# AdaLN block: the attention stage as two loops, one over the attention products and one over the low-rank products

**Profiler page.** One profiled execution on the slowest core, in us unless ns is written; L12 is line 12 of the kernel. 1 busy time (PEld: TensorE's weight loads), 2 busy tenths in 40 slices (PEclk: granted clock), 3 DMA queues, 4 the chain that ended last, 5 costly groups with the idle time before them and its releaser, 6 DMA issues.

```text
span 1254.8 us, 15132 instructions
## 1 busy us (share of the span) xinstructions
PE 1170.9 (93%) x5866; PEld 958.8 (76%) x5866; DVE 595.4 (47%) x967; ACT 432.7 (34%) x697; POOL 409.0 (33%) x347
## 2 busy tenths in 40 slices
PE   2886977999997889999999999999999999999998
PEld 2654757888886668888888888888888888888886
DVE  5324547767665543453443444434434444344343
ACT  0124044555663155323322422431332332332231
POOL 1005644555765346732303113113122132130210
PEclk9988887999999889999999999999999999999999
DMA  9887824665666453332113104014014013112101
GB/s 346 310 322 259 327 99 171 236 217 196 229 231 225 152 186 102 136 132 103 68 43 125 57 23 156 1 67 168 1 67 128 40 68 118 51 68 84 51 1 67
DMA packets 55963, 170.39 MB, mean 136 GB/s; under 512 B 5696, under 2 KB 10304, under 8 KB 53824
## 3 DMA queue, kind: packets, MB, share of 16 engines
q1 hardware_dynamic: 55600, 168.54, 37.6%
q10 hardware_dynamic: 272, 0.56, 0.1%
HBM read 127.03 MB, written 42.04 MB: 135 GB/s over the span
## 4 chain that ended last, share of the span: by engine, by line
PE 86%; DVE 5%; DMA 3%; ACT 2%; POOL 2%; issue 1%; SPq 1%; ACTq 0%; DVEq 0%; POOLq 0%
PE bank L552 23%; PE bank L554 23%; PE bank L553 23%; PE bank L712 6%; PE bank L618 4%; PE bank L567 2%; PE bank L587 2%; DVE nrm L1181 1%; DMA w2t_sb<-in_w2t 1%; POOL xr L1481 1%; PE bank L701 1%; ACT h_hi L957 1%; DVE h_lo L1288 1%; DMA xs<-in_wmod 1%; POOL g L1475 1%
## 5 line engine op out<-in xcount | busy, mean ns | idle before, releaser
L1399 DVE SCALAR_TENSOR_TENSOR act<-bank,b_sb,act 128x512 f32<-128x512 f32 (+1 forms) x176 | 132.0, 750 | 375.0 <-PE bank L554 357.8
L1107 ACT ACTIVATE act<-bank,b_sb 128x512 f32<-128x512 f32 (+1 forms) x176 | 121.3, 690 | 501.1 <-PE bank L554 486.4
L552 PE MATMUL bank<-pt,v_hi 128*128 128x512 f32 x688 | 269.7, 392 | 4.2 <-DVE act L1399 4.2
L553 PE MATMUL bank<-pt,v_hi 128*128 128x512 f32 x688 | 268.7, 391 | 0.0
L554 PE MATMUL bank<-pt,v_lo 128*128 128x512 f32 x688 | 268.6, 390 | 0.0
L1571 POOL TENSOR_TENSOR x2t<-gbb_bc,x2t 128x512 f32<-128x512 f32 x64 | 86.5, 1374 | 250.6 <-DMA x2t<-x_dram 250.6
L1409 DVE TENSOR_TENSOR act_lo<-act,act_hi 128x512 fp32r<-128x512 f32 (+1 forms) x176 | 162.2, 922 | 0.9
L552 PEld LDWEIGHTS bank<-pt,v_hi 128*128 128x128 f32 x688 | 129.7, 188 | 34.0 <-DVE act L1399 7.2
L554 PEld LDWEIGHTS bank<-pt,v_lo 128*128 128x128 f32 x688 | 129.7, 189 | 27.2
L553 PEld LDWEIGHTS bank<-pt,v_hi 128*128 128x128 f32 x688 | 129.7, 189 | 26.9
L1288 DVE SCALAR_TENSOR_TENSOR h_lo<-bank,now,h_hi 128x512 fp32r<-128x512 f32 x128 | 90.6, 738 | 101.9 <-ACT h_hi L957 101.7
(11 more groups left out here) (133 smaller groups left out, 1668.3 us busy)
## 6 DMA issues: line engine op xcount, KB each, us to landing
wm_sb<-in_wmod SPq DMA_DIRECT2D x8, 2048.0 KB, 15.4
xr<-in_x SPq DMA_DIRECT2D x32, 512.0 KB, 5.9
x_dram<-xr SPq DMA_DIRECT2D x32, 512.0 KB, 4.1
x2t<-x_dram SPq DMA_DIRECT2D x32, 512.0 KB, 4.1
out<-x2t SPq DMA_DIRECT2D x32, 512.0 KB, 4.9
xs<-in_x SPq DMA_DIRECT2D x7, 2048.0 KB, 8.4
pt_dram<-pt_st SPq DMA_DIRECT2D x8, 1024.0 KB, 8.6
pt<-pt_dram SPq DMA_DIRECT2D x8, 1024.0 KB, 5.8
```

The lines of the kernel that those rows point to most:

```text
L552: nc.tensor.matmul(acc, s_hi, m_hi, start=start, stop=False)
L553: nc.tensor.matmul(acc, s_hi, m_lo, start=False, stop=False)
L1107: nc.scalar.activation(act[0:w, j % 2, :], bank[0:w, j % 2, :], ACT.Silu, bias=b1_sb[0:w, i, 0:1]).then_inc(silu_done, 1)
L1399: nc.vector.scalar_tensor_tensor(act[0:w, j % 2, :], up, b1_sb[0:w, i, 1:2], act[0:w, j % 2, :], ALU.add, ALU.mult).then_inc(act_done, 1)
```

**Starting point.**

- median of three runs: 1253.78 us
- the profiled execution, its own time: 1256.64 us
- its span in the trace: 1254.8 us
- TensorE (PE) busy: 1170.9 us, 93%
- VectorE (DVE) busy: 595.4 us, 47%
- ScalarE (ACT) busy: 432.7 us, 34%
- GpSimd (POOL) busy: 409.0 us, 33%
- mean granted TensorE clock: 0.973 of full speed

**Computes.**

```python
def _L0_attn_ref(x, w1, w2, b2, sparse_mask):
    attn = jnp.einsum('ds,td->st', w1, w2) * sparse_mask      # 1024 x 1024, a band
    y = jnp.einsum('bds,st->bdt', x, attn) + b2
    return jax.nn.gelu(y, approximate=False)

def _L0_ffn_ref(x, U1, V1, U2, V2, b1, b2):
    P = jnp.einsum('bsh,hr->bsr', x, U1)
    H = jnp.einsum('bsr,rf->bsf', P, V1) + b1
    gate, up = (H[..., :INTER], H[..., INTER:])
    act = jax.nn.silu(gate) * up
    Z = jnp.einsum('bsi,ir->bsr', act, U2)
    return jnp.einsum('bsr,rh->bsh', Z, V2) + b2

mod = (_silu(L0_c) @ L0_wmod).reshape(8, 6, 1, -1)
sa, ca, ga, sb, cb, gb = (mod[:, i] for i in range(6))
# ga, gb: kept in sign, at least 0.25 in size
h = _layernorm(x) * (1 + ca) + sa
x = x + ga * _L0_attn_ref(h, ...)
h = _layernorm(x) * (1 + cb) + sb
x = x + gb * _L0_ffn_ref(h, ...)
```

**Patch.** The attention stage becomes two loops. The first goes through all tiles with norm, transposes, `y`, gelu, gate and sum; the x tile stays on the chip in one of three buffers (`xs0`, `xs1`, `xs2`) until the sum is stored, so x is loaded once. The second loop goes through all tiles again: it loads the stored sum from DRAM, normalises it, transposes it and forms P. Both loops write their split blocks into one ring of twelve (`h_hi`, `h_lo`), where before each kind had its own eight, and use three PSUM banks for the transposes, where before it was two; the first two tiles use two. The four banks of `y` are used by token block, and P alternates between two pairs of them. The gelu result has four half-width places. The `wmod` chunks from the seventh on are loaded and multiplied one for each tile. In the first tile the transposes, `y` and the modulation are interleaved. Two of eight additions of a tile, and the rest of the U1 split, move from GpSimd to VectorE; all norms are done by ScalarE in half-width pieces. The gate row of the first tile is spread over the partitions by TensorE, where before it went through DRAM. The feed-forward stage keeps its instructions.

```diff
-            xs = buf(p1, "xs", [P, TT, D])
-            h1_hi = buf(p1, "h1_hi", [P, FB, TOK], F32R)
-            h1_lo = buf(p1, "h1_lo", [P, FB, TOK], F32R)
-            xr = buf(p1, "xr", [P, TT, D])
-            nrm = buf(p1, "nrm", [P, TT, D])
-            g = buf(p1, "g", [P, 2, D])
...
-            h2_hi = buf(p1, "h2_hi", [P, FB, TOK], F32R)
-            h2_lo = buf(p1, "h2_lo", [P, FB, TOK], F32R)
...
+        RING = 12
...
+        (xs0, xs2, nrm, pt_st), WM_AT = tiles_from(
+            PT_AT, ("xs0", [P, TT, D]), ("xs2", [P, TT, D]), ("nrm", [P, TT, D]), ("pt_st", [P, 2, RB, TOK], F32R))
+        xs = [xs0, xs1, xs2]
...
-        WM_PLACE = [0, 1, 2, 3] + [0, 1] * (NCHUNK // 2 - 3) + [2, 2]
+        WM_PLACE = [0, 1, 2, 0, 2] + [0] * (NCHUNK - 5)
+        lent = {1: nrm, 2: xs2}
...
+        def turn_bank(i):
+            return 4 + i % 2 if i < 2 * FB else 4 + (i - 2 * FB) % 3
...
+        def source(t):
+
+            return xs[t % 3] if t < NB else xs[0 if t % 2 else 2]
...
+        POOL_ADDS = [u for u in range(8) if u % TT < TT - 1]
...
+            wm_load(0)
+            wm_load(1)
+            sp.wait_ge(dense_past, 1)
+            wm_load(2)
+            sp.wait_ge(mod_mm, 1)
+            wm_load(3)
+            sp.wait_ge(mod_mm, 3)
+            wm_load(4)
+            sp.wait_ge(mod_mm, 4)
+            wm_load(5)
             sp.wait_ge(attn_mm, FB)
-            sp.wait_ge(dense_past, 1)
-            for q in range(2, 6):
-                wm_load(q)
-            sp.wait_ge(mod_mm, 3)
-            sp.dma_start(xs[:], x_tiles[1]).then_inc(xs_in, 16)
...
+                if b < NCHUNK - 7:
+                    sp.wait_ge(mod_mm, 7 + b)
+                    wm_load(7 + b)
...
+            def next_x2(t):
+                sp.wait_ge(n_ready, (t - 2) * 8 + 8)
+                for n in range(TT):
+                    tile_in_xs(t, n)
...
+            def next_x(t, n):
+                if n < 2:
+                    sp.wait_ge(bn2_done, (t - 3) * 4 + 2 * n + 2)
+                sp.wait_ge(x2_out[n], (t - 3) * 16 + 16)
+                tile_in_xs(t, n)
...
+            def turn(t, k):
+                i = t * FB + k
+                if k % 4 == 0:
+                    pe.wait_ge(n_ready, t * 8 + k + 4)
+                if turn_before(i) is not None:
+                    pe.wait_ge(lo_ready, turn_before(i) + 1)
+                elif turn_bank(i) == 6:
+                    pe.wait_ge(ga_first, 1)
+                for n in range(TT):
+                    last = nc.tensor.transpose(bank[:, turn_bank(i), n * P:(n + 1) * P],
+                                               nrm[:, n, k * P:(k + 1) * P], ident[:])
+                last.then_inc(turned, 1)
...
+            def p_product(b, k):
+                t = NB + b
+                pe.wait_ge(lo_ready, t * FB + k + 1)
+                if k == 0:
+                    if b < 2:
+                        pe.wait_ge(gelu_done, FB * NB - 2 + 2 * b)
+                    else:
+                        pe.wait_ge(pt_lo_ready, b * 2 - 2)
+                slot = (t * FB + k) % RING
+                for r in range(RB):
+                    cols = slice(r * P, (r + 1) * P)
+                    last = three(bank[:, b % 2 * 2 + r, :], u1_hi[:, k, cols], u1_lo[:, k, cols],
+                                 h_hi[:, slot, :], h_lo[:, slot, :], k == 0, k == FB - 1)
+                last.then_inc(p_step, 1)
...
+            turn(0, 0)
+            turn(0, 1)
             mod_product(2)
+            turn(0, 2)
+            turn(0, 3)
+            y_near(0, 0, 0, 2)
+            turn(0, 4)
+            y_near(0, 0, 2, 4)
...
+            for b in range(1, NB):
+                q = 5 + b
+                turn(b, 4)
+                turn(b, 5)
+                y_near(b, 0, 0, 4)
+                turn(b, 6)
+                y_near(b, 0, 4)
+                turn(b, 7)
+                y_end(b, 0)
+                y(b, 1)
+                if b == NB - 1:
+                    pe.wait_ge(mod_placed, NCHUNK)
+                    gate_turn(7, gb_turned)
+                y(b, 2)
+                if q < NCHUNK:
+                    mod_product(q)
+                y(b, 3)
+                turn(b + 1, 0)
+                y(b, 4)
+                if q < NCHUNK:
+                    mod_turn(q)
+                turn(b + 1, 1)
+                y(b, 5)
+                turn(b + 1, 2)
+                y(b, 6)
+                if b == NB - 1:
+                    beta2_product()
+                turn(b + 1, 3)
+                y(b, 7)
+
+            for b in range(NB):
+                t = NB + b
+                for k in range(4):
+                    turn(t, 4 + k)
+                    p_product(b, k)
+                    if b == 0 and k == 0:
+                        beta2_turn()
+                for k in range(4):
+                    if b < NB - 1:
+                        turn(t + 1, k)
+                    p_product(b, 4 + k)
 
 
             def h_waits(b, q, j):
@@ -861,7 +837,7 @@
                 if i % 4 == 0:
                     pe.wait_ge(w_ready, piece_of["u2", i // 4])
...
-            def p_and_turns(b):
-                for k in range(3):
-                    p_product(b - 1, k)
-                pe.wait_ge(n1_ready, b * 4 + 8)
-                for k in range(FB):
-                    turn(turn1(b + 1) + k, k)
-                    if k in (1, 3, 5, 6, 7):
-                        p_product(b - 1, 3 + (1, 3, 5, 6, 7).index(k))
-
-            for b in range(2, NB):
-                for n, h in Y_UNITS:
-                    y(b, n, h)
-                    unit = 2 * n + h
-                    if unit == 1:
-                        pe.wait_ge(n2_ready, b * 4)
-                    if 1 <= unit < 5:
-                        for k in (2 * unit - 2, 2 * unit - 1):
-                            turn(turn2(b - 1) + k, k)
...
+            def hi(t, k):
+                i = t * FB + k
+                if t == 0 and k == 0:
+                    ae.wait_ge(mod_placed, 2)
+                    ae.wait_ge(dense_past, 1)
+                elif t == NB and k == 0:
+                    ae.wait_ge(mod_placed, 8)
+                ae.wait_ge(turned, i + 1)
+                old = i - RING
+                if 0 <= old < NB * FB:
+                    ae.wait_ge(y_done, old // FB * 8 + 8)
+                elif old >= NB * FB:
+                    ae.wait_ge(p_step, old - NB * FB + 1)
+                col = (SCALE1 if t < NB else SCALE2) + k
+                nc.scalar.activation(h_hi[:, i % RING, :], bank[:, turn_bank(i), :], ACT.Copy,
...
+            def gelu(b, u):
+                ae.wait_ge(y_done, b * 8 + u + 1)
...
+                norm(b + 1, 0, 0)
+                split(0)
+                gelu(b, 1)
+                norm(b + 1, 0, 1)
+                norm(b + 1, 0, 2)
+                gelu(b, 2)
+                split(1)
+                norm(b + 1, 0, 3)
+                gelu(b, 3)
+                split(2)
+                for k in range(4):
+                    hi(b + 1, k)
+                    norm(b + 1, 1, k)
+                    gelu(b, TT + k)
+                    if k == 0:
+                        split(3)
+
+            for b in range(NB):
...
+            def gated(b, u):
+                n, h = u % TT, u // TT
+                cols = slice(h * HALF, (h + 1) * HALF)
+                pool.wait_ge(gelu_done, b * 8 + u + 1)
+                if n == 0:
+                    if b == 0:
+                        pool.wait_ge(ga_first, h + 1)
+                    else:
+                        pool.wait_ge(ga_in[h], b * 16)
+                nc.gpsimd.tensor_tensor(g[:, n, :], g[:, n, :], ga_bc[:, cols], ALU.mult).then_inc(g_ready, 1)
+                if u in POOL_ADDS:
+                    pool.wait_ge(g_ready, b * 8 + u + 1)
+                    nc.gpsimd.tensor_tensor(xs[b % 3][:, n, cols], g[:, n, :], xs[b % 3][:, n, cols],
+                                            ALU.add).then_inc(x2_pool, 1)
 
```

More of the change, by code:

```diff
@@ L176, in adaln_block, with nbytes, tiles_from @@
[L176 to L183, removed]
+        def nbytes(shape):
+            return -(-math.prod(shape[1:]) * 4 // 32) * 32
+        def tiles_from(at, *tiles):
+            made = []
+            for name, shape, *dt in tiles:
+                made.append(nc.alloc_sbuf_tensor_at(name, shape, dt[0] if dt else F32, offset=at))
+                at += nbytes(shape)
+            return made, at
@@ L230, in adaln_block @@
         u1_ready = sem("u1_ready")
[L231 to L234, removed]
+        xs_in = [[sem(f"xs_in{p}{n}") for n in range(TT)] for p in range(2)]
+        x2_out = [sem(f"x2_out{n}") for n in range(TT)]
         bn1_done = sem("bn1_done")
@@ L401, in _ @@
                 sp.dma_start(w2t_sb[:, k, :], w2t[rows, :]).then_inc(w_in[k], 16)
[L403 to L408, removed]
-                wm_load(q)
-            sp.wait_ge(attn_mm, FB)
-            sp.wait_ge(dense_past, 1)
-            for q in range(2, 6):
```

(280 more changed lines are left out.)

958 lines of the change are left out of this document (329 added, 629 removed).

**Estimate beforehand.** The prediction took TensorE to bound the kernel, its work nearly unchanged. From 1253.8 us it took 32 for idle time filled and 9 for the clock, and added 5 for small waits: 1218 us, range 1198 to 1240.

**Effect.** Run time went down by 3.5%.

The kernel after takes 1210.28 us (median of four runs, 1204.3 to 1212.34), the kernel before 1253.17 us: a ratio of 0.965, 95% interval 0.961 to 0.969, or 43 us less. The span of the profiled execution falls from 1254.8 to 1209.7 us. TensorE's busy time falls from 1170.9 to 1152.1 us, though it does nearly the same matmuls (5866 before, 5882 after), and its idle time (span less busy time) from 83.9 to 57.6 us.

The account below looks back on a forecast made before the run.

Parts of the forecast that it names:

- The middle is full, two loops gain nothing there.: Middle of the attention stage: TensorE already 39.63 us busy of 40 at full clock, so two loops can gain nothing.
- 54 us of idle time can be had, 60% of it, 32 us, will be.: Stretches from 40 to 480 us: TensorE idle 54 us in all; the new order fills 60%, saving 32 us.
- 9 us from the clock.: Weak stretches, at granted clocks of 0.83, 0.79 and 0.87: the clock held up through them saves 9 us.
- the forecast of 36 us: Whole kernel: net saving from 32 us of idle time and 9 us of clock, less 5 us of small waits.
- The end of the stage is weak because one tile's norm, transposes and P run alone there.: End of the attention stage: one tile's norm, transposes and P run alone, a weak stretch that the new order fills.
- GpSimd has 18 us of work a tile and 1.6 us of small ones, near TensorE's 20, small waits of 5 us.: Attention tile: GpSimd's 14 operations at 1288 ns, 18.0 us, plus 1.6 us; TensorE stays in front; small waits cost 5 us.
- The prediction's own terms for TensorE: Attention tile: 16.4 us of y and 4.8 us of transposes; some 2.5 us more with a wmod chunk.
- The bytes stay.: Loads: reading the sum back replaces the second load of x, so the bytes moved stay the same.
- the risks: Attention loop: GpSimd or late loads in VectorE's fixed order cost 6 us on eight tiles, about 1260 us; slower: chance 0.09.

**Why the prediction was right.**

The forecast was 1218 us, faster; measured were 1210 us. **The main cause of the outcome:** the joined loop of the kernel before had two ends at which TensorE stood idle and then ran at a low clock, and the change takes most of that away. Of the 43 us, 22 to 24 belong to the start and remain when the six late `wmod` chunks (the seventh to the twelfth) are left out of both kernels (1224.4 us for the kernel before, 1200.2 us for the kernel after); without the chunks, the attention products (`y`) of tiles 1 and 2 with the low-rank products (P) of tile 0 take 106.1 us in the joined loop and 76.6 us in two loops. The other 19 to 21 us come from where the chunks stand: leaving them out saves 30 us in the kernel before (1254.7 to 1224.4 us) and 10 us in the kernel after (1210.3 to 1200.2 us).

- *"The middle is full, two loops gain nothing there."* It held. `y` of tiles 3 to 6 with P of tiles 1 to 4 take 144.6 us before and 157.2 us after, where four late chunks now stand among them, and 144.5 against 145.8 us without the chunks.
- *"54 us of idle time can be had, 60% of it, 32 us, will be."* It held: the idle time of TensorE fell from 83.9 to 57.6 us, by 26 us, the new small waits included. The prediction's net of 32 less 5 for such waits is 27 us. The 60% had no row behind it, so that it comes out this near is partly luck.
- *"9 us from the clock."* Matmuls that nobody reads, put into the waits of the kernel before, raised its mean granted clock from 0.973 to 0.990 and made it 7 us faster (1254.4 to 1247.3 us), with every dependency left in place. The Trainium skill, "TensorE: Matmul & The Clock Gate", section "Terms", prices time at a low clock at that time times the share of pulses withheld. The mean clocks make that 21 us between these two kernels, and 17 us if only busy time at the low clock is counted (54.5 and 20.3 us, half of it withheld); 7 us were measured, so that here it came out far too large. The likely reason, which no run isolates, is that work stretched by the clock costs nothing where a wait follows it in any case. In the change itself TensorE's busy time fell by 19 us for nearly the same matmuls, where 9 us were forecast. With the 26 us of idle time that makes the 45 us between the two profiles, and this term is where the forecast of 36 us came out small.
- *"The end of the stage is weak because one tile's norm, transposes and P run alone there."* This step failed. Without the chunks, the last piece (`y` of tile 7, P of tiles 5 to 7) takes 69.8 us in the joined loop and 69.4 us in two: the order of the tiles costs next to nothing there. With its two chunks the piece takes 88.6 us in the joined loop, so that two chunks of 2.6 us cost 19 us. TensorE waited 5.9 us for the load of the twelfth chunk and 4.1 us for the gate made from it, and its product then ran at half clock (3.64 us, where the eleventh took 1.9). The buffer of that chunk was free at 391.1 us, when the eleventh chunk's product ended, but its load was issued only at 398.2 us: the queue had first to store a block of the sum, for which it waited until GpSimd's addition at 397.8 us. It landed at 408.0 us, and TensorE had asked for it at 402.1. The saving was forecast for the right stretch and for the wrong reason, so that this part of the number is luck. The kernel before, in time (start us, us):

```profile
391.17 7.01 SPq L434 DMA_DIRECT2D x_dram<-xr  x2
398.22 0.43 SPq L406 DMA_DIRECT2D xs<-in_wmod  x1
...
408.01 3.64 PE L587 MATMUL bank<-xs,c_pad 128*32 128x512 f32 x16 [5.88 <-DMA xs<-in_wmod]
...
418.96 0.30 PE L673 MATMUL bank<-ident,gate_feat 128*64 128x128 f32 x1 [4.11 <-DVE gate_feat L1234]
```

- *"GpSimd has 18 us of work a tile and 1.6 us of small ones, near TensorE's 20, small waits of 5 us."* Near: without chunks GpSimd is busy 102.54 of 106 us and sets the 20.7 us of a tile. With a chunk TensorE leads again and is busy all of the 21.9 us of tiles 4 and 5. The prediction's own terms for TensorE add up to 21.2 us, and 23.7 with a chunk, which is more than was measured. The gating took 1372 ns on average in the attention loop, not the 1288 ns of the joined one. The Trainium skill, "GPSIMD Engine Reference", section 3.1, gives for an elementwise addition of two float32 tensors with 2048 elements a partition 1.96 times VectorE's time. Here the addition of 512 a partition takes 1304 ns on GpSimd and 792 ns on VectorE, 1.65 times, and these times are the ones that count here. By them the two additions of a tile moved to VectorE take 2.6 us off the engine that had no slack, which is an estimate, as no run moved them back.
- *"The bytes stay."* They did, 170.4 MB before and 169.9 MB after. But the change has a new wait that the prediction only named among the risks. A tile's buffer is reloaded only after its sum has been stored, and early in the attention loop this is on the chain. From the chain of work that ended last in the kernel after, in order of time (start us, us, what):

```profile
128.06 7.31 DMA x_dram<-xs
...
137.79 10.81 DMA x_dram<-xs
...
151.46 7.94 DMA xs<-in_x
...
160.04 0.68 DVE bn L1160
```

VectorE, which works in a fixed order, stands before the statistics of a tile whose load has not landed (6.0 us between 120 and 190 us), and the splits behind them wait too. Tiles 2 and 3 take 27.7 and 26.3 us, where tiles 4 and 5 take 21.9. With the chunks and their loads left out, tile 3 takes 20.1 us and tile 2 still 27.5. The DMA share from 160 to 200 us is 0.90, and it was 0.26 in the same stretch before.

What stays open: of the 22 to 24 us at the start, the order of VectorE's statistics is shown to be worth 6 us (with tile 1's statistics taken ahead of tile 2's splits the kernel before took 1248.0 against 1254.4 us). The slow clock there is worth 3 to 7 us by single profiles (`y` of tiles 1 and 2 with P of tile 0 took 116.0 us, and 113.0 and 109.2 us in two kernels whose waits are filled alike up to there). The first gates are worth 3 to 6 us (put back through DRAM in the kernel after, they made 1213.6 us, not clearly apart from 1210.3). These parts can overlap. That the rest is the second norm and P of tile 0 standing alone is read from the trace (TensorE waits 4.7 us for the first split block and 2.1 us for the next norm), and no run isolates it. Nor was any of the other parts of the change run alone: the third bank for the transposes, the ring of twelve split blocks, x loaded once, the moved additions and the norms in halves on ScalarE.

**What to carry to other kernels.**

A software-pipelined loop whose middle is full can still lose tens of microseconds at its ends. Cut both traces into pieces that hold the same work and compare them before crediting a new loop order. Work that has to be done some time and is independent of the tile (here the late chunks) can cost far more than its own time at the ends of such a loop, and less than it where it is spread over the tiles: 30 us against 10 us for the same six chunks, of 15.6 us of TensorE's time. Idle time on TensorE can cost more than itself through the clock, but here by much less than the low-clock time suggests; unread matmuls put into the waits are a way to measure it.

**What was not expected of the hardware.**

Filling TensorE's waits with unread matmuls made the kernel before faster, 1247.25 against 1254.44 us, at a granted clock of 0.990 against 0.973. The same matmuls with one of the seven groups put ahead of the wrong `wmod` product gave nothing, 1254.06 against 1254.69 us. And the same 2.6 us of TensorE work, a `wmod` chunk, cost 1.2 us in the best tiles of the attention loop (21.9 against 20.7 us), where GpSimd has nearly no slack, and over 9 us each at the end of the joined loop (88.6 against 69.8 us for two of them, waits included).
